# A two-layer language-model tower on one core: first norm in two halves, experts' tiles by fours, new order tables

**Trace summary.** One profiled execution on the slowest core, in us unless ns is written; L12 is line 12 of the kernel. 1 busy time (PEld: TensorE's weight loads), 2 busy tenths in 40 slices (PEclk: granted clock), 3 DMA queues, 4 the chain that ended last, 5 costly groups with the idle time before them and its releaser, 6 DMA issues.

```text
span 579.8 us, 8810 instructions
## 1 busy us (share of the span) xinstructions
PE 515.8 (89%) x3356; PEld 230.0 (40%) x3356; DVE 370.0 (64%) x682; ACT 270.5 (47%) x343; POOL 195.8 (34%) x130
## 2 busy tenths in 40 slices
PE   0099989999979999999999996999999999898886
PEld 0034343443534344443335443333543345354432
DVE  3346549969746788766856647667576856964330
ACT  0056545245745432774356864433456245345323
POOL 6877310010220502013400089311493019319210
PEclk9999999979987999999999999799899999999899
DMA  1840130300220341021100031012100000000011
GB/s 24 184 119 18 19 66 17 68 2 1 39 48 2 113 90 31 1 71 43 38 2 1 4 109 36 1 53 59 39 0 1 0 2 2 0 2 0 1 37 37
DMA packets 16289, 20.03 MB, mean 35 GB/s; under 512 B 8972, under 2 KB 10028, under 8 KB 16112
## 3 DMA queue, kind: packets, MB, share of 16 engines
q1 hardware_dynamic: 15224, 18.42, 13.5%
q0 software_dynamic: 1024, 1.05, 1.0%
HBM read 13.48 MB, written 1.26 MB: 25 GB/s over the span
## 4 chain that ended last, share of the span: by engine, by line
PE 71%; DVE 12%; issue 5%; POOL 5%; ACT 3%; SPq 2%; DMA 1%; DVEq 0%; ACTq 0%; POOLq 0%
PE sums_ps L916 17%; PE slot L887 12%; PE sums_ps L939 6%; PE slot L1070 6%; PE slot L1021 5%; PE slot L999 4%; PE slot L1107 3%; PE slot L961 3%; DVE mx L717 3%; POOL hs L457 3%; PE slot L894 2%; PE slot L1121 2%; PE slot L1122 2%; SPq L386 2%; PE slot L908 2%
## 5 line engine op out<-in xcount | busy, mean ns | idle before, releaser
L450 POOL TENSOR_TENSOR rstd<-veps,minus_half 128x8 f32<-128x8 f32 (+1 forms) x20 | 40.7, 2036 | 200.0 <-DVE veps L648 122.1
L717 DVE TENSOR_REDUCE mx<-slot 128x2 f32<-128x1024 f32 (+2 forms) x80 | 86.3, 1113 | 26.0 <-PE slot L925 14.4
L887 PE MATMUL slot<-tp,w_s 64*128 64x512 f32 (+1 forms) x320 | 87.3, 627 | 2.3 <-DVE tp L851 1.6
L559 ACT ACTIVATE work<-slot 128x1024 f32<-128x1024 f32 (+1 forms) x80 | 72.2, 939 | 32.8 <-PE slot L925 21.5
L480 POOL TENSOR_TENSOR gx<-gx,tp 128x512 f32<-128x512 f32 x32 | 40.2, 1272 | 126.9 <-DMA gx<-gate_rows 99.4
L784 DVE TENSOR_TENSOR work<-work,slot 128x1024 f32<-128x1024 f32 x48 | 58.5, 1220 | 37.8 <-ACT work L577 35.9
L577 ACT ACTIVATE work<-slot 128x1024 f32<-128x1024 f32 x48 | 49.1, 1024 | 69.7 <-PE slot L887 69.5
L916 PE MATMUL sums_ps<-work,w 128*64 128x512 f32 x256 | 62.4, 612 | 1.4 <-ACT work L612 1.4
L491 POOL TENSOR_TENSOR sums<-sums,work 128x1024 f32<-128x1024 f32 x24 | 59.5, 2478 | 3.5 <-ACT work L598 2.0
L1070 PE MATMUL slot<-gx,w_s 64*128 64x512 f32 (+1 forms) x256 | 51.3, 611 | 0.9 <-POOL gx L480 0.9
L999 PE MATMUL slot<-ks,qs 48*128 48x512 f32 (+3 forms) x192 | 39.9, 441 | 6.0 <-DMA ks<-rope_a 3.6
(11 more groups left out here) (139 smaller groups left out, 715.0 us busy)
## 6 DMA issues: line engine op xcount, KB each, us to landing
gx<-gate_rows SPq DMA_DIRECT2D x64, 128.0 KB, 3.1
w_s<-in_wcat SPq DMA_DIRECT2D x2, 1042.0 KB, 10.9
qs<-rope_b SPq DMA_DIRECT2D x32, 64.0 KB, 2.4
ks<-rope_b SPq DMA_DIRECT2D x16, 64.0 KB, 2.3
qs<-rope_a SPq DMA_DIRECT2D x16, 64.0 KB, 2.3
out<-hs SPq DMA_DIRECT2D x8, 128.0 KB, 2.2
hs<-in_table,idx POOLq DMA_INDIRECT x32, 2.7
ks<-rope_a SPq DMA_DIRECT2D x8, 64.0 KB, 2.3
```

The costliest lines, as they stand in the source:

```text
L559: act.activation(dst[:, :, 0:n], slot[:, :, 0:n], ACT.Exp, scale=0.25).then_inc(emptied_by(b, name), 1)
L717: dve.tensor_reduce(mx[:, b % 2, :, heads[0]:heads[0] + n, blk, c], slot[:, :, 0:n * w].rearrange("p g (s w) -> p g s w", s=n), AX.X, ALU. ...
L887: ins = pe.matmul(slot[0:w.shape[1], c, :], w, src[D * c:D * c + D, :], start=True, stop=stop, skip_group_check=True, tile_position=(D * c ...
```

**Old kernel.**

| what | value |
|---|---|
| time, median of 3 runs | 580.34 us (578.49 to 585.57) |
| the profiled execution: its time, its span | 581.96 us, 579.8 us |
| mean granted TensorE clock | 0.969 |
| TensorE matmul busy | 515.8 us, 89% |
| VectorE busy | 370.0 us, 64% |
| ScalarE busy | 270.5 us, 47% |
| GpSimd busy | 195.8 us, 34% |
| TensorE's share of the chain that ended last | 71% |

**Task.**

```python
h = jnp.where((x != 0)[..., None], jnp.take(W.T, x, axis=0), 0)   # x is 4 x 1024, W.T is 4360 x 64
n = layernorm(h)
h = h + softmax(n @ n.T / 8) @ n                                  # per sequence
y = layernorm(h)
...                                                                # y: causal attention, 4 heads of 16, 2 kv heads, rope
flat = rmsnorm(y, ln2_w)
probs = softmax(flat @ router_w.T)
tp, ti = top_k(probs, 2)                                           # tp is then divided by its sum
for e in range(8):
    hh = silu(flat @ w1[e].T) * (flat @ w3[e].T)                   # 170 hidden features
    out = out + weights[:, e:e + 1] * (hh @ w2[e].T)
h = h + (y + out)
...                                                                # full attention with one head of 64, then a 32-expert top-1 layer
```

**Change tried.** The gathers of each sequence become two steps of four. For the first sequence a semaphore of its own tells of the first four; the mask, the moments, the power, the scaling and the transposes are made for four row tiles and then for the other four. The scaling of the projection weights by the norm weights moves behind the last score step of the first sequence. The experts come in groups of four: four tiles of 128 features, then two shared tiles. In a shared tile the first factor is now computed as the second was, in one matmul of 64 columns for each expert and half of the rows. The point in the chain at which the last two gated row sets are made moves from behind tile 3 to behind tile 4. One wait is added to the router step. ORDER and SLOTS are new strings, of 596 digits for 592 and of as many for the slots as before.

```diff
-for _e in range(0, NE, 2):
-    MOE += [(_e,), (_e + 1,), (_e, _e + 1)]
+for _e in range(0, NE, 4):
+    MOE += [(_e + _n,) for _n in range(4)] + [(_e, _e + 1), (_e + 2, _e + 3)]
...
-_moe_gx = _moe.index("moe.3") + 1
+_moe_gx = _moe.index("moe.4") + 1
...
-CHAIN = (["gather", "norm1", "x1", "x1T"] + with_weighing("s1", T, 3)
+CHAIN = (parts("gather", GATHERS) + ["norm1", "x1", "x1T"] + with_weighing("s1", T, 3)
...
 ORDER = (
-    "01002120030000001000002010201212121310200111210121113310232003012030100131032000133003001000200201011023111310"
...
-    "332333321233323332323222133210133333332323")
+    "00101201000000201033010010001201210111121032100111302021232333122210003002010213030013003002000203030011011121"
...
+    "3211333331332332332333122223132323333330132323")
...
             def step(b, name, stem, k):
                 if stem == "gather":
...
-                    for t in range(T):
+                    for t in range(T // GATHERS * k, T // GATHERS * (k + 1)):
                         pool.indirect_dma_start(hs[:, b, t, :], None, a["table"],
-                                                bass.IndirectOffsetOnAxis(idx[:, b, t:t + 1], 0)).then_inc(gathered[b], 16)
+                                                bass.IndirectOffsetOnAxis(idx[:, b, t:t + 1], 0)) \
+                            .then_inc(signal["half_gathered"] if b == 0 and k == 0 else gathered[b], 16)
...
-                if stem == "norm1":
-                    power(b, signal["var1"], 1, signal["rstd1"])
+                if stem == "norm1" and b == 0:
+                    for h in range(GATHERS):
+                        tiles = first_tiles(h)
+                        wait_apart(pool, signal["var1"], h + 1)
+                        pool.tensor_tensor(rstd[:, 0, 0, tiles], veps[:, 0, 0, tiles], minus_half[:, 0, tiles], ALU.pow) \
+                            .then_inc(signal["rstd1"], 1)
...
+                if stem == "norm1" and b == 0:
+                    dve.wait_ge(signal["idx_loaded"], 16)
+                    link(dve.tensor_scalar(keep[:], idx[:], 0, None, ALU.not_equal))
+                    for h in range(GATHERS):
+                        tiles = first_tiles(h)
+                        dve.wait_ge(gathered[0] if h else signal["half_gathered"], 16 * T // 2)
+                        link(dve.tensor_tensor(hs[:, 0, tiles], hs[:, 0, tiles], dup(keep[:, 0, tiles]), ALU.mult))
+                        moments(0, tiles).then_inc(signal["var1"], 1)
+                        centred(0, tiles)
+                        if h == 0:
+                            dve.wait_ge(signal["rstd1"], 1)
+                            scaled(0, tiles).then_inc(signal["x1_ready"], 1)
...
-                    if b == 0:
-                        dve.wait_ge(signal["w_loaded"], 16 * 3)
...
+                if stem == "s1" and b == 0 and k == T - 1:
+                    dve.wait_ge(signal["w_loaded"], 16 * 3)
...
+                    if b:
+                        wait_emptied(dve, b - 1, "router")
...
+            def hidden_tile(slot, name, k, rows_of):
+
+                width = P // len(MOE[k])
+                for n, e in enumerate(MOE[k]):
+                    src = rows_of(e)
+                    for c in range(C):
+                        ins = pe.matmul(slot[width * n:width * n + width, c, :],
+                                        weight(name, c, P * k + width * n, width), src[D * c:D * c + D, :],
+                                        start=True, stop=True, skip_group_check=True, tile_position=(D * c, width * n))
+                return ins
...
                 if stem == "moe":
-                    done(project(empty(b, name, 0), "w1", rows(b, "xp3"), P * k, P))
+                    done(hidden_tile(empty(b, name, 0), "w1", k, lambda e: rows(b, "xp3")))
```

More of the change, by code:

```diff
@@ L73 @@
               for k, g in enumerate(TOGETHER) for u in g}
+MOE_LAG = 2
+GATHERS = 2
 def parts(name, n):
@@ L87, in with_weighing @@
     return out + pairs
-_moe = with_weighing("moe", NM, 2)
-_moe_gx = _moe.index("moe.3") + 1
+_moe = with_weighing("moe", NM, MOE_LAG)
+_moe_gx = _moe.index("moe.4") + 1
 _gx = parts("gx", NE)
@@ L103 @@
 ORDER = (
-    "01002120030000001000002010201212121310200111210121113310232003012030100131032000133003001000200201011023111310"
[L105 to L108, removed]
-    "332333321233323332323222133210133333332323")
+    "00101201000000201033010010001201210111121032100111302021232333122210003002010213030013003002000203030011011121"
+    "13200030010312001001032000202110010031011002110021113031232210212120112122101212210210221221221212121111113000"
+    "22201332332300032133222321222322323223223233230002020303000012030100303100331202000313001233333033033233322123"
+    "10331113113130313101110111001110212201100113122301031020232122130012310023000130003200113222233121122211212233"
+    "11212333331103333031302121112111210130112312233022022322320223323302112233223222223212231330332303330310331231"
+    "3211333331332332332333122223132323333330132323")
 def in_order():
@@ L124 @@
 SLOTS = (
[L125 to L129, removed]
+    "01201201201201212012012012012020120120120120120120121021021021021021012012010101201021021010102102120120102102"
+    "10210120210212012012120120210210120120210120210210210210210210201210201201201021021021021021201210210210212012"
+    "01021021021021012012102102101021021021021021012021012012012012011201201201201201021202102102101201201201201202"
+    "10210210210210210210210210210120120210212102102102102102102102102102102101201212012120120120120120120120101021"
+    "021021020121021021021021")
 TASKS = {"x1T": 1, "c1T": 1, "x2T": 1, "qk": 1, "rope": 1, "v": 1, "negm": 1, "otT": 1, "yT": 1, "wo": 1, "x3T": 1,
@@ L276, in tower @@
         names = """started ident_loaded idx_loaded w_loaded w_ready const_loaded w2_loaded memset_pool memset_dve
-            filled step_v var1 rstd1 x1_ready var2 rstd2 x2_ready x2_scaled rope_ready qkh_ready qkl_ready mxt_ready
+            half_gathered filled step_v var1 rstd1 x1_ready var2 rstd2 x2_ready x2_scaled rope_ready qkh_ready qkl_ready mxt_ready
             var3 rrms3 x3n_ready res_ready ex_ready gw_ready gx_ready var4 rstd4 x4_ready qh_ready ka_ready
@@ L357, in by_half, with first_tiles, wait_x1 @@
             return x.rearrange("p (r c) d -> p c r d", c=C)
+        def first_tiles(h):
+            return slice(T // GATHERS * h, T // GATHERS * (h + 1))
+        def wait_x1(eng, b):
+            eng.wait_ge(signal["x1_ready"], b + GATHERS)
         def run(eng_step):
@@ L369, in _ @@
             sp.dma_start(ident[:], a["ident"]).then_inc(signal["ident_loaded"], 16)
-            sp.wait_ge(gathered[0], 16 * T)
+            sp.wait_ge(gathered[0], 16 * T // 2)
             sp.dma_start(lnw[:], a["lnw"]).then_inc(signal["w_loaded"], 16)
@@ L446, in _, with power @@
             pool.memset(minus_half[:], -0.5).then_inc(signal["started"], 1)
-            def power(b, ready, n, done):
-                wait_apart(pool, ready, b + 1)
+            def power(b, ready, n, done, more=0):
+                wait_apart(pool, ready, b + 1 + more)
                 pool.tensor_tensor(rstd[:, b, 0:n, :], veps[:, b, 0:n, :], minus_half[:, 0:n, :], ALU.pow).then_inc(done, 1)
@@ L453, in step @@
                 if stem == "gather":
-                    if b == 0:
+                    if b == 0 and k == 0:
                         wait_apart(pool, signal["idx_loaded"], 16)
-                    for t in range(T):
+                    for t in range(T // GATHERS * k, T // GATHERS * (k + 1)):
                         pool.indirect_dma_start(hs[:, b, t, :], None, a["table"],
-                                                bass.IndirectOffsetOnAxis(idx[:, b, t:t + 1], 0)).then_inc(gathered[b], 16)
-                    if b == 0:
+                                                bass.IndirectOffsetOnAxis(idx[:, b, t:t + 1], 0)) \
+                            .then_inc(signal["half_gathered"] if b == 0 and k == 0 else gathered[b], 16)
+                    if b == 0 and k == GATHERS - 1:
                         pool.memset(ones[:], 1.0).then_inc(signal["memset_pool"], 1)
@@ L465, in step @@
                         pool.memset(others[:], 0.0).then_inc(signal["memset_pool"], 1)
-                if stem == "norm1":
-                    power(b, signal["var1"], 1, signal["rstd1"])
+                if stem == "norm1" and b == 0:
[4 more added lines that the diff above has]
+                            .then_inc(signal["rstd1"], 1)
+                if stem == "norm1" and b:
+                    power(b, signal["var1"], 1, signal["rstd1"], GATHERS - 1)
                 if stem == "c1T":
@@ L637, in wait_att_read, with moments, centred, scaled @@
                 before = [p for p in PLAN[:POS[b, name]] if p[1] in ("x1", "x4", "x5")]
-                if before:
+                if before and before[-1][1] == "x1":
+                    wait_x1(dve, before[-1][0])
+                elif before:
```

(43 more changed lines are left out.)

**Estimate beforehand.** TensorE was taken to set the pace over most of the span, busy 515.8 of 579.8 us. Start, experts and tables summed as 580.3 - 4 + 0.5 - 2 = about 575 us, range 565 to 583.

**Outcome.** Change in run time: +5.2%.

The change made the kernel slower: 610.15 us (median, 606.33 to 612.99) against 581.14 us, a ratio of 1.0518 with a 95% interval from 1.0471 to 1.0566. Ratios and intervals leave out executions that were slow for their kernel; medians and ranges take all.

What follows compares the result with a forecast made beforehand.

Steps and rivals of the forecast that it cites:

- the new tables: New ORDER and SLOTS strings over the span outside the start: idle gaps close or widen, put at a net gain of 2 us.
- The start: First sequence's gathers, norm and transposes, made in halves: TensorE through the transposes at about 26.6 us, 4 us won on the path.
- The experts' tiles: First factor's pair tiles in the expert stage take the second factor's form: sixteen times 0.03, half a microsecond, no gain.
- The way to a slower end: Middle, three sequences sharing three slots: new waits, 12 us more idle and 4 us of clock, giving 592 us; slower, chance 0.07.

**Why the prediction was wrong.**

It forecast 575 us, between 565 and 583, and within 2% as the likeliest case. The kernel took 610 us, 5.2% more.

**The main cause is the new tables, which were priced at a gain of 2 us.** The tables are the strings that set the order of all steps and their slots. With all other edits kept and the order and slot tables of before put back, the kernel took 582.4 us, 1.0066 of the kernel before (1.0031 to 1.0100), instead of 1.0518 (1.0471 to 1.0566). So the tables cost about 26 us: (1.0518 - 1.0066) x 581 us. The step that failed is the one that took the existing idle time from the profile and supposed that a new order would narrow it, without following the new order through the queue that feeds TensorE.

**Part of it is shown.** In the new order SyncE's queue holds the fourth sequence's 18 row transfers right ahead of a small transfer, the placing of the third sequence's score maxima. The 18 can't begin before TensorE has made the second sequence's last score tile (210 us) and take 11.3 us to issue, about 0.63 us each; TensorE's next step needs the placing, and one soon behind it the transfers. It stood 13.6 us. In the kernel before, the same transfers took as long, but TensorE had other work, mostly expert tiles, and was busy 9.92 of the 10 us from 210 to 220 us; after, it was 0.93. With only 4 of the 18 transfers sent the wait was 4.7 us and the kernel took 603.9 us. With the placing moved ahead of the transfers the wait only went to the next step that needs these (11.0 us there, 609.9 us in all). With the placing ahead and other score steps for TensorE meanwhile the wait was gone and the kernel took 599.9 us: about 10 us of the 26, give or take 5 by the two intervals.

**The other 16 us are not settled.** In the profiled execution of that last kernel, its fastest, 12.5 us were left against the tables of before: the same matmul instructions were busy 6.9 us longer and TensorE idled 5.6 us more. The longer work goes with a lower granted clock (0.93 to 0.95 in the mean of its executions, where with the tables of before it was 0.96 to 0.97). That the two long waits bring the clock down was tested and fell: with matmuls that nobody reads in the whole of both waits the clock stayed full through both and fell among the score steps behind, and the time stayed at 610.8 us. That it comes from causal score steps of two sequences side by side without expert tiles between is argued only, and can't be all of it: in that profiled execution the clock, taken as one minus the granted clock summed over time, lost 11.6 us more than with the tables of before, and 6.5 us of these came behind 290 us, where it fell only from 470 us on, long after the last causal step (300.6 us). The run that pulled expert tiles forward took 634.4 us, and ScalarE then loaded its function tables 14 times more, 18 us. Whether the order or the slots make the rest was not tested.

**The start: right in size, wrong in its worth.** The prediction put the end of the first transposes at 26.6 us and took the 4 us as won on the path, from halving the first norm. They ended at 26.7 us instead of 30.55. But with the old tables the win was gone by 62 us: the second sequence's power still began at 40.1 us, behind the same gathers in GpSimd's queue, and that kernel was 0.7% slower than the kernel before. The edits apart from the tables had been priced at a gain of 3.5 us together; they cost about 4 (0.0066 x 580 us). With the new tables TensorE still had idled 3.9 us less by 110 us, and from there to 290 us it idled 17.7 us more.

**The experts' tiles: right.** The first factor's shared tiles were put at 1.09 us each; sixteen took 17.4 us, 1.09 each.

**The way to a slower end was named, with another cause and at too low a price.** Longer waits in the middle, with a lower clock, were put at 592 us, from 12 us of idle time and 4 us of clock, at a chance of 0.07. They were laid to three sequences that share three slots; the longest was for a transfer in SyncE's queue. In the middle, from 110 to 290 us, idle time grew by 17.7 us and not by 12, and over the whole span TensorE was busy 10.9 us longer, where 4 had been put for the clock.

**What to carry to other kernels.**

A table that orders the work of several engines can't be priced as "gaps may close": list, for each queue, what stands ahead of the transfers that the bottleneck waits for, when those may start and how long they take to issue, and check that the bottleneck has work meanwhile. A wait taken away in a queue can stand again at the next step that needs the same queue, as it did here, so follow it two steps on. An early gain in one of several interleaved streams can be lost again where the engine that feeds the next stream isn't relieved as well.

**What the runs showed of the hardware.**

Issuing counts: one row transfer of 64 KB took 0.63 us to issue and 2.4 us (median) to land, but 18 in one queue took 11.3 us to issue, most of the 13.6 us that TensorE stood. The Trainium skill, "DMA: Bandwidth & Descriptors", section "Issuing engines are not separate DMA queues", says that issuing from several engines saves only the sequencer's issue time, "usually small relative to the DMA itself". For one transfer the trace has a quarter (0.63 beside 2.4 us); for a row of them in one queue the issue decided: with 4 instead of 18 the wait was 4.7 us.

TensorE's granted clock fell to 0.50, its 1.2 GHz level, not only behind idle time: in the run with both waits filled it fell at 229 us, after 19 us in which TensorE was busy 18.8 us.

```profile
228.00:229.00 1.00, 1.00 (x24) 0.88 (x22) 0.20 (x1) 0.95 (x3) 0.39 (x1) 1.00 0.62 197
229.00:230.00 1.00, 1.00 (x20) 0.82 (x18) 0.49 (x1) 0.71 (x1) 1.00 (x2) 0.56 0.66 199
230.00:231.00 1.00, 1.00 (x14) 0.64 (x8) 0.81 (x1) 0.10 (x1) 1.00 (x1) 0.50 0.50 182
```

A switch between silu and exponential on ScalarE cost 1.283 us of loading each time. The Trainium skill, "ScalarE: Activation LUTs", section "What ACT_TABLE_LOAD costs", gives the same 1283 ns for the load; the trace agrees.
